# The order of stages in the third layer of an eight-layer attention and expert kernel: norm, transpose and projections of a group moved to an earlier round

## What was changed

The string of the third layer gets another order and other lags, and the class that holds a layer counts a stage with lag 2 among the users of `front_ring` (it counted lag 1 alone) and lists stages of lag 2 ahead of the rest. The lists of the other layers stay as they were.

```diff
-        for item, lag in order:
+        for item, lag in sorted(order, key=lambda one: -max(one[1], 1)):
             if item[0] in ("L", "M", "H", "S", "P", "N", "D"):
                 continue
-            part = self.front if lag == 1 else self.mid if item[0] in ("C", "E", "Y") else self.body
+            part = self.front if lag >= 1 else self.mid if item[0] in ("C", "E", "Y") else self.body
             part.extend([item] * uses.get(item[0], 1))
@@
     l1x = Layer(2, "l1x", stages(
-        "F+ QK+ S1 L++ T0- T1- P0 A0- P1 M++ V+ S0+ X0- W0-"),
+        "S1 L++ T0- T1- P0 A0- P1 S0+ V+ X0- M++ F++ W0- QK++"),
         narrow, (6, 7), 16, 8 ** -0.5, True)
```

## The computation

```python
xn = _layernorm(x, axis=-1)                       # (128, 64, 128)
q = (xn @ Wq.T + bq) * 8 ** -0.5                  # 16 heads of 8
k = ctx_1024 @ Wk.T + bk
v = ctx_1024 @ Wv.T + bv
scores = jnp.einsum('bhtd,bhsd->bhts', split(q), split(k)) + add_mask[:, None, None, :]
probs = softmax(scores, axis=-1)
out = jnp.einsum('bhts,bhsd->bhtd', probs, split(v))
x = x + tanh(g_xattn[1]) * (out.transpose(0, 2, 1, 3).reshape(bsz, tgt_len, 128) @ Wo.T + bo)
```

## The kernel as it stood

| what | number |
|---|---|
| time, median of 3 runs | 3862.03 us |
| profiled execution, its own time | 3870.81 us |
| profiled execution, span | 3869.0 us |
| PE, PEld, DVE busy over the span | 80%, 62%, 64% |
| ACT, POOL busy over the span | 47%, 29% |
| TensorE granted clock over the span | 0.862 |
| stretch 1250 to 1600 us (third layer): PE, DVE, ACT, POOL busy | 277.05, 275.16, 167.26, 121.56 us |
| same stretch: granted clock, DMA share | 0.83, 0.08 |

### Profiler output for the unedited kernel

One profiled execution on the slowest core, in us unless ns is written; L12 is line 12 of the kernel. 1 busy time (PEld: TensorE's weight loads), 2 busy tenths in 40 slices (PEclk: granted clock), 3 DMA queues, 4 the chain that ended last, 5 costly groups with the idle time before them and its releaser, 6 DMA issues.

```text
span 3869.0 us, 105176 instructions
## 1 busy us (share of the span) xinstructions
PE 3110.3 (80%) x39266; PEld 2409.4 (62%) x39266; DVE 2460.9 (64%) x6694; ACT 1814.5 (47%) x4207; POOL 1136.5 (29%) x1185
## 2 busy tenths in 40 slices
PE   6999977888896787767699757776397999999955
PEld 5888864555553455557599745555396777777744
DVE  5666655777775778665354466667424666666579
ACT  4777754666663445422133233332144566566511
POOL 2222223333332333245500033343501322232211
PEclk9999998999997788768799966655599999999966
DMA  3000000000002000011177611110262000000000
GB/s 98 8 8 8 8 17 17 8 7 7 8 9 76 19 19 20 15 31 36 67 250 253 233 29 33 29 33 13 93 215 74 13 16 13 13 16 13 8 18 26
DMA packets 166016, 181.59 MB, mean 47 GB/s; under 512 B 45824, under 2 KB 142848, under 8 KB 165120
## 3 DMA queue, kind: packets, MB, share of 16 engines
q1 hardware_dynamic: 139728, 139.20, 11.1%
q0 software_dynamic: 25600, 28.64, 2.7%
q10 hardware_dynamic: 432, 10.19, 0.6%
HBM read 65.58 MB, written 33.03 MB: 25 GB/s over the span
## 4 chain that ended last, share of the span: by engine, by line
PE 37%; issue 23%; DVE 17%; POOL 7%; DMA 6%; SPq 4%; ACT 3%; another core or an unknown queue 2%; DVEq 0%; POOLq 0%; ACTq 0%
PE ps L970 31%; DMA scr_y<-acc 4%; PE ps L1188 3%; POOL probs L948 3%; POOL arena_b L857 2%; DVE oT L2097 2%; SPq L692 2%; DVE mx L1991 2%; DMA arena_a<-kT 1%; PE ps L1021 1%; POOL rstd L925 1%; DVE probs L1993 1%; DVE den L2004 1%; DVE mx L1987 1%
## 5 line engine op out<-in xcount | busy, mean ns | idle before, releaser
L970 PE MATMUL ps<-small,xcT 128*64 128x64 f32 (+6 forms) x2976 | 408.7, 347 | 75.2 <-DVE oT L2097 47.2
L948 POOL TENSOR_TENSOR probs<-probs,den 128x1024 f32<-128x1024 f32 x128 | 243.2, 1900 | 764.2 <-DVE den L2006 764.2
L970 PE MATMUL ps<-small,oT 128*64 128x128 f32 (+1 forms) x2304 | 320.0, 292 | 52.8 <-ACT oT L1644 19.4
L970 PEld LDWEIGHTS ps<-small,oT 128*64 128x64 f32 (+1 forms) x2304 | 279.4, 154 | 106.1 <-ACT oT L1651 27.9
L1636 ACT ACTIVATE pT<-ps 128x512 f32<-128x512 f32 x512 | 278.6, 595 | 135.3 <-PE ps L1188 134.6
L970 PE MATMUL ps<-xcT,small 128*128 128x256 f32 x640 | 243.3, 518 | 106.7 <-ACT xcT L1546 66.0
L1644 ACT ACTIVATE oT<-ps 64x512 f32<-64x512 f32 x512 | 288.8, 588 | 79.8 <-PE ps L970 76.8
L925 POOL TENSOR_TENSOR rstd<-veps,neghalf 128x2 f32<-128x2 f32 (+1 forms) x192 | 147.1, 766 | 609.4 <-DVE veps L1887 384.7
L970 PE MATMUL ps<-arena_b,qT 64*64 64x64 f32 (+3 forms) x10056 | 284.8, 232 | 16.3 <-issue 11.9
L1188 PE MATMUL ps<-small,probs 128*128 128x128 f32 x2048 | 284.1, 283 | 9.9 <-ACT pT L1636 8.8
L936 POOL DMA_DIRECT2D arena_a<-kT x416 | 217.2, 528 | 247.1 <-ACT kT L1569 231.1
(11 more groups left out here) (299 smaller groups left out, 7181.4 us busy)
## 6 DMA issues: line engine op xcount, KB each, us to landing
wbuf<-parts SPq DMA_DIRECT2D x70, 704.0 KB, 3.5
wbuf<-parts_b SPq DMA_DIRECT2D x39, 512.0 KB, 3.0
scr_y<-acc SPq DMA_DIRECT2D x109, 128.0 KB, 3.4
xcT<-in_ctxT SPq DMA_DIRECT2D x96, 128.0 KB
arena_a<-kT SPq DMA_DIRECT2D x608, 8.0 KB
xcT<-scr SPq DMA_DIRECT2D x70, 128.0 KB, 2.3
arena_a<-kT POOLq DMA_DIRECT2D x416, 8.0 KB
xn<-scr SPq DMA_DIRECT2D x39, 128.0 KB, 2.2
```

Source lines behind the costliest of these rows:

```text
L948: pool.tensor_tensor(pr, pr, rv[:, t, 0:nh].unsqueeze(2).to_broadcast([P, nh, S]), ALU.mult).then_inc(s_probs.sem, 1)
L970: return nc.tensor.matmul(o, lhsT, rhs, start=start, stop=stop, skip_group_check=True)
```

## Measured

Change in run time: +3.0%.

| | before | after |
|---|---|---|
| time, median of 8 runs | 3858.83 us (3851.10 to 3866.21) | 3974.18 us (3965.08 to 3981.51) |
| profiled execution, its own time | 3870.81 us | 3974.24 us |
| its span | 3869.0 us | 3972.4 us |
| granted TensorE clock over the span | 0.862 | 0.855 |

The kernel became slower: ratio 1.0298, 95% interval 1.0281 to 1.0315, so 115 us by the medians.

What follows compares the result with a forecast made beforehand. The prediction took the third layer's loop, now including VectorE's softmax, as the bound: 16.43 us a round against 13.3, so 3.1 us in each of about 30 rounds, 93 us, giving 3955 us, range 3912 to 3988 us.

Steps and rivals of the forecast that it cites:

- The loop outside the softmax before: Third layer, old order: a round closes from QK over the spread, S0 and TensorE to the next QK, without VectorE's softmax.
- VectorE's order is what counts: Third layer, new order: VectorE does the softmax of S0 before xn of group i+2, so the softmax enters the loop.
- The length of the new loop, 16.43 us: Third layer, new round: 8.61 QK to S0, 2.22 to softmax, 3.73 softmax, 0.60 xn, 1.27 F to QK.
- The low estimate of 15.3 us: Third layer, new loop with both QK and S0 short: about 15.3 us, an estimate.
- The length of a round before, 13.3 us: Third layer, old kernel: key evictions from 1201.4 to 1614.4 us, 413.0 / 31, taken as one round per group.
- The clock: Third layer, new loop: QK took 1.10 or 2.07 us, S0 1.98; about 15.3 us if both short, 17.4 if long.
- What the change was to give: Third layer: F's eviction covered by W0 and S1 starting at once; small, neither shortens the loop.
- The strongest way to the other side: Third layer: earlier spread, VectorE without gaps, round about 12.5 us, 25 us saved, 3837 us; faster by over 0.3% had 0.04.

## Afterwards

### Why the prediction was right

The forecast was 3955 us, 93 us over before, in a range of 3912 to 3988 us; measured were 3974.18 us, 115 us over. The path that was forecast is the one that the runs show. The length of the old round was wrong and that of the new one too short, and by luck the two partly cancelled.

In what follows F is the transpose of xn on TensorE, QK the projections that use it, S0 the scores of a group's first tile, and the spread the small DMAs that bring the keys from QK to S0.

The main cause of the slowdown: the new order puts VectorE's scaling of the rows for group i+2 (xn) behind its softmax of the scores of group i+1, while the transpose and the projections that need xn stand in the same round. As VectorE runs in order, the softmax joins the loop from one projection to the next, and a round of the third layer grew from 13.77 to 17.28 us. With that one stage put back in front of the softmax the changed kernel took 3863.36 us against 3846.44 for the kernel before on the same chip; with that one stage put behind the softmax in the kernel before, and nothing else changed, it took 3958.52 us, 2.9% more.

Point by point:

- *The loop outside the softmax before.* The prediction said that a round before closes on TensorE after the spread of the keys and the first half of the scores, without the softmax. Right on the softmax: in the stretch from 1250 to 1600 us TensorE never waited for xn before, and after the change it waited for it in every round, 61.4 us in 21 waits. The spread was the last thing awaited in the round that was read; over the stretch before it held TensorE up 16 times in about 25 rounds, 15.1 us in all.
- *VectorE's order is what counts.* Right. In one round of the kernel after, rstd, the last input of xn, was ready at 1421.17 us and xn ran at 1427.28, straight behind the softmax. The Trainium skill (Perfetto Trace Analysis, section Tensor Engine Instruction) says that ScalarE, VectorE and GpSimd take their queues strictly first in, first out. By that rule xn cannot pass a softmax that is itself waiting, and the trace agrees: VectorE stood idle 2.57 us before the softmax with xn's inputs nearly or fully ready.
- *The length of the new loop, 16.43 us.* The links were right, one was mis-sized. Measured on the round of the kernel after that begins at 1411.70 us: QK to S0 9.69 us (forecast 8.61), S0 to the softmax 2.23 (2.22), the softmax and xn up to the start of F 4.05 (3.73 and 0.60; F starts before xn has ended), F to QK 1.44 (1.27); together 17.41. Nearly all of the missing microsecond is QK itself: it was taken at 1.10 us from a fast place and took 2.04 us in this round. Before, QK took 1.10 us in about half of the rounds; after, 1.8 to 2.05 us in every one, and the mean of a projection matmul rose from 522 to 655 ns in the stretch from 1250 to 1600 us. The low estimate of 15.3 us, for short matmuls, comes out at 15.5 us with the 1.09 us that a short S0 took.
- *The length of a round before, 13.3 us.* This step was wrong. It took 413.0 us, the time between the first and the last key eviction of a row, for 31 rounds. That row begins with the second group's eviction, so its 31 evictions have 30 gaps; a round took 13.77 us. The slip made the old round too short by 0.45 us, the mis-sized QK made the new one too short by 0.85 us, and they partly cancelled: 3.1 us a round forecast, 3.51 measured. With 13.77 us for the old round and nothing else changed the forecast would have been about 80 us over before. Of the 22 us that were missed, 0.4 us in 30 rounds is 12; the head of the layer, which the sum left out, is 5 more, and what follows the last key eviction gave 7 back. The remaining 12 us are the difference between the medians (115 us apart) and the two profiled executions (103 us apart), which no row assigns.
- *The clock.* The prediction kept long and short matmuls mixed and named 17.4 us as the loop with long ones. The mean round came close to that end: in the stretch from 1250 to 1600 us 12 of 20 rounds had a long QK and a long S0 and took 17.3 to 17.6 us (one 19.5); the other 8 had a long QK and a short S0 and took 16.5 to 16.7 us. Before, TensorE was busy for 277.05 us in the 350 us stretch at a granted clock of 0.83; after, for 247.59 us at 0.74, so a larger part of the stretch was at the lower of the two levels, 1.2 GHz, and a smaller part at 2.4 GHz. Ahead of F and the long QK in every round of the kernel after TensorE had stood idle 2.6 to 3.4 us for xn. The Trainium skill (TensorE: Matmul & The Clock Gate, Part 1) says that the clock is throttled by default and that activity releases it. The kernels before and after agree, as the emptier stretch has the lower clock; the changed kernel with half of the spread left out does not fit so simply, with 251.22 us busy at 0.85 and idle times of about 3.3 us for xn. TensorE's longer busy time in 30 rounds, 361.29 us against 326.40, goes with the lower clock; how much of the 3.51 us a round the clock causes was not isolated.
- *What the change was to give.* The prediction called the covered eviction of F and the early S1 small and outside the loop. The wait for F's eviction, 16.7 us in 26 rounds before, did vanish, and the kernel with all of the change except the late xn was still 0.4% slower than before (interval 0.26% to 0.61%). So these parts give nothing net. The forecast did not have that small loss, and its cause stays open: the wait for the spread grew to 36.4 us in the stretch against 15.1, now that the values' projection no longer stands between QK and the scores, but a round was only 0.14 us longer than before, 4 of the 17 us.
- *The strongest way to the other side*, a spread ready earlier and a VectorE without gaps, did not happen: even with half of the spread left out the changed kernel took 3908.00 us, 1.6% more than before, and TensorE still waited 73.1 us for xn in the stretch.

### What to carry to other kernels

In a software pipeline whose engines run in order, look past how busy an engine is and trace what has to happen between a stage of one round and the same stage of the next. A short operation with early inputs (0.6 us of scaling here) placed behind a long one that waits for a late producer inherits that wait, and if its result feeds the same producer, the long operation is now in the loop: here, behind a softmax of 3.7 us, it made every round 3.5 us longer, with no instruction added on any engine that computes. Before moving a consumer to an earlier round, move its producer on every engine ahead of anything that depends on this round's late data.

When a per-round time is taken from the first and last start of a row, check how many rounds there should be and whether the stretch cuts one off.

### What the runs showed of the hardware that was not expected

Shortening one link of a loop gave more than the link. With half of the key spread left out, TensorE's wait for it, 1.34 to 2.17 us in 12 of 20 rounds, was all but gone, and a round was 1.79 us shorter. The granted clock in the stretch was 0.85 in place of 0.74, and a score matmul took 752 ns in place of 862. In the kernel after the scores took 1.98 us in each of the 12 rounds in which they had waited that long, and 1.09 us in each of the 8 in which they had waited 0.3 us or less. An idle time is not the only thing that goes with long matmuls: the four projection matmuls took over 1.8 us in every round of the kernel after, behind an idle time of 2.6 us or more for xn, but they took 2.07 us in about half of the rounds of the kernel before too, where TensorE never waited for xn in that stretch. The rows show these together and do not tell cause from effect.

Issuing the 8 small DMAs of the spread kept the SyncE queue busy for 5.33 us, and S0 began 1.26 us after the last of them was issued (1420.13 to 1421.39), in the kernel after:

```profile
1414.80 5.33 SPq L692 DMA_DIRECT2D arena_a<-kT  x8
```
